# Weighting graph 1's rows ahead of the normalisation, and a new order of the engines' queues

### What is the reference?

```python
# layer 0: masked attention with the adjacency as bias
scores = q @ k.T / sqrt(16) + adj * W_e[h]      # 8 heads
x = _layernorm(x + (softmax(where(adj, scores, -inf)) @ v) @ W_o.T)
# layer 1: attention whose mask is (1 - adj) * -1e9, under a leaky relu
out = attn @ (x @ fc_w + fc_b)                  # 8 heads
x = _layernorm(x + sigmoid(out @ fp_w + fp_b + x))
```

### Which lines change?

For graph 1 the gather and the product with `wf` are exchanged. Before, each piece formed (one-hot x X1) x `wf`. Now the projection and the residual are multiplied by `wf` before mean and deviation are known: `y @ wf`, with `WS[:, 0:D] = W_o^T wf` as a product formed once on chip and `WS[:, D:2D]` minus the column sums of `wf`. Then the mean times the column sums is added (`less_means`), each row is scaled by its deviation (`weighted_rows`, giving XW), and the one-hot gathers XW directly into the bank of the row sums, of which tanh is taken. Graph 0 keeps its way. `W_o` itself is loaded beside its transpose (128 more columns in the late load). Two variances get their epsilon on VectorE rather than GpSimd. The queues of all five engines are put in a new order.

```diff
+            def fold_projection():
+                pe.wait_ge(norm_sb, 1)
+                for n, left in enumerate((wo, ones[:])):
+                    last = mm(M_BANK[2][:, n * D:(n + 1) * D], left, wf[:])
+                last.then_inc(weighted_ps, 1)
+            def project_weighted(r):
...
+                for t in range(TH_):
+                    i = half * TH_ + t
+                    mm(yw_bank[half][t], xT[1][:, i * P:(i + 1) * P], wf[:], t == 0 or half == 1, False)
+                pe.wait_ge(on_sb, r + 1)
+                for t in range(TH_):
+                    last = mm(yw_bank[half][t], ONT[:, t * P:(t + 1) * P], WS[:, 0:D], False, t == TH_ - 1 or half == 1)
+            def gather(p, js):
...
+                    pe.wait_ge(weighted[j], 1)
+                    for t in range(TH_):
+                        at = (half * TH_ + t) * P
+                        last = mm(sum_bank[p][:, at:at + P], RAW[1][:, half, j * HALF + t * P:j * HALF + t * P + P],
+                                  XW[:, j, :], j == 0 and t == 0, p == 1 and j == NT - 1 and t == TH_ - 1)
 TensorE's queue:
             scores_row(7)
             values_row(5)
-            fold_heads((4, 5))
-            fold_heads((6, 7))
+            outputs_to_rows(0, 0)
             scores(16)
             values_row(6)
-            fold_columns((7, 6, 5, 4))
-            fold_columns((3, 2, 1, 0))
             scores(17)
...
-            second_sums(1, 0)
             rows_in(2, 1)
-            second_sums(2, 1)
-            order_bad()
 ScalarE's queue:
+            one_hot(1, 0)
             exp(31)
-            gathered_out(0)
-            one_hot(1, 0)
+            gathered_out()
+            first_rows(2)
             outputs_out(3)
-            first_rows(2)
-            normed_out(3)
             one_hot(1, 1)
+            normed_out(3)
+            weighted_rows(2, (0, 1))
+            weighted_rows(3, (1,))
             sums_tanh(0)
-            gathered_out(1)
-            gathered_out(2)
             sums_tanh(1)
             sums_tanh(2)
 VectorE's queue:
-            normalise(3, (0,))
             first_stats(2)
             gaps_reached(dve)
+            less_means(2)
             gaps_needed(dve)
+            normalise(3, (0,))
+            normalise(3, (1,))
             gaps_met(dve)
-            normalise(3, (1,))
             weights_and_sums(dve)
             check_sums(dve)
             first_stats(3)
+            less_means(3)
+            weighted_rows(3, (0,))
             first_rows(3)
+            bad_out()
             second_rows(0)
-            bad_out()
             second_rows(1)
             second_rows(2)
 GpSimd's queue:
             masks_row(0)
             less_high(0)
+            masks_row(2)
             less_high(1)
-            masks_row(2)
             masks_row(3)
+            masks_row(1)
             low_part(0)
             low_part(1)
-            masks_row(1)
             fold_bias()
+            squares()
             masks_half(0)
-            squares()
+            masks_half(1)
             below_largest(0, 0)
```

More of the change, by code:

```diff
@@ L94, in gnn_kernel @@
         bf = sb("bf", [P, D])
+        WS = sb("WS", [P, 2 * D])
+        TW = sb("TW", [P, NT, D])
         FB = sb("FB", [P, H, D])
@@ L148, in gnn_kernel @@
         OUT = [rows_in_place(QM[b]) for b in range(B)]
-        GT = [QM[2], ATM[1][:, 0:N]]
+        GT = QM[2]
+        XW = ATM[1][:, 0:N].rearrange("p (t d) -> p t d", t=NT)
         RM = [sb("RM", [P, N]), QM[3]]
@@ L217, in gnn_kernel @@
         norm_sb = sem("norm_sb")
+        weighted_ps = sem("weighted_ps")
+        weighted_sb = sem("weighted_sb")
         roots = sem("roots")
@@ L258, in gnn_kernel @@
         y_mv = sem("y_mv")
+        yw_ps = sem("yw_ps")
+        less_mean = sem("less_mean")
+        weighted = [sem(f"weighted{t}") for t in range(NT)]
         y_rs = sem("y_rs")
@@ L835, in project_out @@
                 last.then_inc(y_ps, 1)
-            def gather(p, half, js):
-                b, halves = PIECES[p]
-                if js[0] == 0:
+            def fold_projection():
[4 more added lines that the diff above has]
+            def project_weighted(r):
+                half = ROWS[r][1]
+                if r == 2:
                     pe.wait_ge(biased, STEPS + 1)
-                if b == 1 and js == (TH_,):
-                    pe.wait_ge(x1_tile, 1)
-                else:
-                    pe.wait_ge(x1_sb, 2 * b + 1 + js[-1] // TH_)
-                pe.wait_ge(onehot, 2 * b + half + 1)
-                for j in js:
[L851 to L854, removed]
+                    pe.wait_ge(weighted_sb, 1)
+                else:
+                    pe.wait_ge(less_mean, 2)
+                for t in range(TH_):
[4 more added lines that the diff above has]
+                    last = mm(yw_bank[half][t], ONT[:, t * P:(t + 1) * P], WS[:, 0:D], False, t == TH_ - 1 or half == 1)
+                last.then_inc(yw_ps, 1)
+            def gather(p, js):
+                half = PIECES[p][1][0]
+                pe.wait_ge(onehot, 2 + half + 1)
+                for j in js:
+                    pe.wait_ge(weighted[j], 1)
[3 more added lines that the diff above has]
+                                  XW[:, j, :], j == 0 and t == 0, p == 1 and j == NT - 1 and t == TH_ - 1)
+                if p == 1 and js[-1] == NT - 1:
+                    last.then_inc(z_ps, 1)
             def gather_both(j):
@@ L863, in gather_both @@
                     pe.wait_ge(max_rows, 2)
-                last = mm(gather_bank[0], X1[0][:, j, :], RAW[0][:, j // 2, j % 2 * N:(j % 2 + 1) * N], j == 0, j == NT - 1)
+                last = mm(M_BANK[2], X1[0][:, j, :], RAW[0][:, j // 2, j % 2 * N:(j % 2 + 1) * N], j == 0, j == NT - 1)
                 if j == NT - 1:
@@ L875, in rows_in @@
                     pe.wait_ge(g_cols, 1)
-                mm(sum_bank[p][:, rows.start * P:rows.stop * P], ident[:], flat3(XB[b][:, rows, :]), True, False)
+                last = mm(sum_bank[p][:, rows.start * P:rows.stop * P], ident[:], flat3(XB[b][:, rows, :]), p == 0, p == 2)
+                if p == 2:
+                    last.then_inc(z_ps, 1)
             def second_sums(p, half):
@@ L882, in second_sums @@
                 for t in rows:
-                    last = mm(sum_bank[p][:, t * P:(t + 1) * P], GT[PIECES[p][0]][:, t * P:(t + 1) * P], wf[:], False, t == rows[-1])
+                    last = mm(sum_bank[p][:, t * P:(t + 1) * P], GT[:, t * P:(t + 1) * P], wf[:], False, t == rows[-1])
                 if half == PIECES[p][1][-1]:
@@ L965, in fast_tensor @@
             scores_row(2)
+            project_v(1, M_BANK[0])
             values_row(0)
             scores_row(3)
+            fold_heads((0, 1))
             values_row(1)
-            project_v(1, M_BANK[0])
             scores_row(4)
             values_row(2)
+            fold_heads((2, 3))
+            fold_heads((4, 5))
             scores_row(5)
+            fold_heads((6, 7))
+            fold_columns((7, 6, 5, 4))
             values_row(3)
             scores_row(6)
+            fold_columns((3, 2, 1, 0))
@@ L975, in fast_tensor @@
             values_row(4)
-            fold_heads((0, 1))
-            fold_heads((2, 3))
             scores_row(7)
             values_row(5)
-            fold_heads((4, 5))
-            fold_heads((6, 7))
+            outputs_to_rows(0, 0)
             scores(16)
             values_row(6)
-            fold_columns((7, 6, 5, 4))
-            fold_columns((3, 2, 1, 0))
             scores(17)
+            values_row(7)
+            scores(18)
+            outputs_to_rows(0, 1)
+            scores(19)
@@ L987, in fast_tensor @@
             largest_to_columns(0)
-            scores(18)
-            values_row(7)
-            scores(19)
             scores(20)
-            outputs_to_rows(0, 0)
-            outputs_to_rows(0, 1)
             norms()
+            normed_to_columns(0)
             scores(21)
+            outputs_to_rows(1, 0)
+            project_out(0)
+            scores(22)
+            outputs_to_rows(1, 1)
             values(0, (0, 1))
-            scores(22)
             scores(23)
-            normed_to_columns(0)
@@ L1000, in fast_tensor @@
             values(0, (2, 3))
-            project_out(0)
-            outputs_to_rows(1, 0)
-            outputs_to_rows(1, 1)
             scores(24)
             scores(25)
+            normed_to_columns(1)
+            fold_projection()
             values(1, (0, 1))
+            scores(26)
             values(1, (2, 3))
+            scores(27)
             largest_to_columns(1)
-            normed_to_columns(1)
-            scores(26)
-            gather_both(0)
-            scores(27)
-            outputs_to_rows(2, 0)
@@ L1014, in fast_tensor @@
-            outputs_to_rows(2, 1)
-            scores(28)
-            project_out(1)
+            project_out(1)
+            outputs_to_rows(2, 0)
+            scores(28)
+            outputs_to_rows(2, 1)
```

(133 more changed lines are left out.)

21 lines of the change are left out of this document (11 added, 10 removed).

### Where does the old version spend its time?

How to read it: one execution, slowest core, us unless ns; L and a number is a source line. 1 busy time by engine, 2 the same in 40 slices (tenths; PEclk the granted TensorE clock), 3 DMA queues, 4 the chain that set the end, 5 groups by cost and what they waited for, 6 DMA issues and landing times.

```text
span 87.9 us, 1560 instructions; the slowest of 8 cores (86.1 to 87.9 us)
## 1 busy us (share of the span) xinstructions
PE 67.4 (77%) x512; PEld 38.4 (44%) x512; DVE 69.6 (79%) x155; ACT 54.4 (62%) x80; POOL 56.7 (65%) x73
## 2 busy tenths in 40 slices
PE   5999795769945799999779959999989679970000
PEld 5842324215210253594535745764625476660000
DVE  3744939999999999959999999999988764958200
ACT  6014199886947666767799956991999352157000
POOL 6708369999998990007999579926968504677100
PEclk9999999999999999999999999999999999999955
DMA  2898999985967699940000000000000000000720
GB/s 23 260 247 216 330 287 285 338 321 209 371 203 168 142 221 191 325 153 0 0 0 0 0 0 7 4 0 4 0 0 7 4 0 0 0 0 0 181 61 19
DMA packets 6429, 10.06 MB, mean 114 GB/s; under 512 B 400, under 2 KB 3856, under 8 KB 6416
## 3 DMA queue, kind: packets, MB, share of 16 engines
q1 hardware_dynamic: 5888, 9.65, 37.7%
q10 hardware_dynamic: 528, 0.26, 1.0%
HBM read 7.81 MB, written 2.10 MB: 113 GB/s over the span
## 4 chain that ended last, share of the span: by engine, by line
POOL 35%; DVE 15%; issue 14%; ACT 11%; DMA 8%; POOLq 6%; SPq 1%; PE 1%; DVEq 1%
DVE TE L1318 12%; POOL ATM L1534 11%; DMA late_in<-late 8%; POOL RAW L1568 8%; ACT TE L1089 6%; POOL nrm L1606 3%; POOLq L1579 3%; POOL RES L1551 3%; POOL SPL L1556 3%; POOL RS L1575 3%; POOL ATM L1624 2%; POOLq L1574 2%; POOLq L1592 2%; ACT X L1098 1%; DVE TE L1340 1%
## 5 line engine op out<-in xcount | busy, mean ns | idle before, releaser
L1089 ACT ACTIVATE TE<-TE 128x1024 f32<-128x1024 f32 (+1 forms) x33 | 33.2, 1033 | 7.8 <-DVE TE L1318 6.2
L1340 DVE SCALAR_TENSOR_TENSOR TE<-ATM,early_in,scores 128x1024 f32<-128x1024 f32 (+1 forms) x17 | 19.8, 1210 | 1.1 <-PE scores L594 1.0
L1534 POOL TENSOR_TENSOR ATM<-RAW,ZB 128x512 f32<-128x512 f32 (+1 forms) x12 | 18.0, 1521 | 3.1 <-DVE ZB L1301 3.1
L1318 DVE SCALAR_TENSOR_TENSOR TE<-ATM,early_in,scores 128x512 f32<-128x512 f32 x24 | 16.3, 736 | 0.4 <-PE scores L717 0.4
L717 PE MATMUL scores<-QM,KF 32*128 32x512 f32 x64 | 9.1, 637 | 5.3 <-DVE TE L1318 5.2
L594 PE MATMUL scores<-QK 96*128 96x256 bf16 x64 | 9.4, 273 | 0.8 <-DVE TE L1340 0.6
L772 PE MATMUL outputs<-TE,V 128*32 128x256 f32 x128 | 8.2, 383 | 1.6 <-ACT OS L1082 0.9
L737 PE MATMUL outputs<-TE,V 128*32 128x512 f32 x64 | 8.5, 605 | 0.0
L594 PE MATMUL scores<-RAW,X 128*128 128x256 f32 (+1 forms) x24 | 8.2, 462 | 0.4 <-DVE X L1384 0.3
L594 PEld LDWEIGHTS scores<-QK 96*128 96x128 bf16 x64 | 5.6, 97 | 4.5 <-DVE TE L1340 2.5
L717 PEld LDWEIGHTS scores<-QM,KF 32*128 32x128 f32 x64 | 2.7, 183 | 9.2 <-DVE TE L1318 4.8
(11 more groups left out here) (147 smaller groups left out, 121.4 us busy)
## 6 DMA issues: line engine op xcount, KB each, us to landing
A<-adj SPq DMA_DIRECT2D x2, 1024.0 KB, 13.2
RAW<-adjT SPq DMA_DIRECT2D x3, 512.0 KB, 13.2
QK<-qk_parts SPq DMA_DIRECT2D x4, 384.0 KB, 5.8
fold_in<-folds SPq DMA_DIRECT2D x2, 512.0 KB, 11.0
qk_parts<-SPL SPq DMA_DIRECT2D x2, 384.0 KB, 3.5
RAW<-adjT SPq DMA_DIRECT2D x2, 256.0 KB, 5.4
qk_parts<-SPL SPq DMA_DIRECT2D x2, 256.0 KB, 3.3
early_in<-early SPq DMA_DIRECT2D x1, 388.0 KB, 3.7
```

The costliest lines, as they stand in the source:

```text
L1089: nc.scalar.activation(TE[s % RING][:, e * n:(e + 1) * n], TE[s % RING][:, e * n:(e + 1) * n], ACT.Exp).then_inc(exped, 1)
L1318: last = nc.vector.scalar_tensor_tensor(TE[k % RING][:, e * N:(e + 1) * N], edges, we[:, h:h + 1], scores_of(k)[:, e, :], ALU.mult, ALU.add)
L1340: nc.vector.scalar_tensor_tensor(TE[k % RING][:, e * n:(e + 1) * n], ATM[1][:, bass.ds(signs[h] + half * NT * HALF + e * n, n)], we[:, h:h ...
L1534: last = G_.tensor_tensor(ATM[b][:, to:to + n], RAW[b][:, half, a:a + n], ZB[b][:, half, a:a + n], op)
```

### What were the times without the change?

| what | value |
|---|---|
| time, median of 3 | 90.52 us (90.14 to 94.22) |
| time of the profiled execution | 90.31 us |
| span of its slowest core (first to last instruction) | 87.9 us |
| VectorE busy | 69.6 us (79%) |
| TensorE busy | 67.4 us (77%) |
| GpSimd busy | 56.7 us (65%) |
| ScalarE busy | 54.4 us (62%) |
| VectorE busy, 40 to 50 us | 9.90 of 10 us |
| VectorE busy, 75 to 80 us | 3.79 of 5 us |

### What happened to the run time?

New time over old: 0.9769, so faster.

| | before | changed |
|---|---|---|
| median of all its executions | 90.60 us (90.14 to 94.22, 10) | 89.92 us (88.18 to 92.91, 10) |
| ratio, 95% interval | 1 | 0.9769 (0.9715 to 0.9823) |
| time minus the longest of the eight spans | 2.4 us in the profiled execution, 2.5 to 3.4 in 21 later ones | 1.7 to 1.8 us in all 12 |
| median span of a core, profiled execution | 87.0 us | 85.9 us |

The ratio compares only executions in which no core was held up, 88.18 to 89.33 us for the changed kernel, while the medians contain all. By the ratio the gain is 0.0231 x 90.6 = 2.1 us.

The account below looks back on a forecast made before the run. VectorE was taken to bound the kernel until the last score step, then ScalarE trails. Terms of -0.9, -0.4, -0.9 and -0.7 us sum to -2.9 us from 90.52: 87.6 us, 8 times in 10 between 86.0 and 89.7.

Parts of the forecast that it names:

- The folds' hole: VectorE's 1.04 us hole before the bias at 39.86, scores behind 2.05 us of folding matmuls; folds go earlier: -0.9 us.
- ScalarE trails: After VectorE's last bias: statistics come a step earlier, but a 1.15 us one-hot and two copies delay ScalarE: -0.4 us.
- Normalisation ahead of the gap checks: Last rows on VectorE: normalised before the last gap checks, transposes ended at 68.90, reciprocal began at 70.05: -0.9 us.
- The tail: Graph 1's gathered sums skip copy and second product; tanh 1.5 to 2 us sooner, last power only about 0.7 us.
- The rival: Low parts, a mask row (2.3 us) later, miss first graph-1 scores; ScalarE keeps 1.6 us extra: 91.5 us; no own chance.

### Why was the prediction right, and why its sum was not?

The forecast was 87.6 us, faster, between 86.0 and 89.7; measured were 2.1 us less than before (ratio 0.9769, 0.9715 to 0.9823), 88.2 to 89.3 us in the executions compared. The direction and the range held. The sum of -2.9 us did not hold term by term.

**The main cause.** The gain has two sources. One is not work at all: about 1.0 us went of the time beyond the longest span (2.4 to 3.4 us before, 1.7 to 1.8 us changed), and with it a last packet of program code that was fetched there. With 8 VectorE instructions added to a path that is never taken, and nothing else, the kernel before went from 2.7 to 3.4 us beyond its longest span to 1.8 us, and from 91.24 to 89.22 us (0.9827, 0.9755 to 0.9900); the 0.6 us by which this ratio is more than 1.0 us stands in the longest spans of a few executions and is not explained. The other is the work: the median core's span fell by 1.1 us in the profiled executions (87.0 to 85.9 us), and by 1.3 us over all of them (87.2 to 85.9 us, those of before timed later).

How the second part divides between the new order of the queues and the exchange of gather and product, which gives the change its name, is only in part shown. The exchange alone in the old order made the kernel slower, 91.96 us (ratio 1.0157). Taken out of the changed kernel with nothing put in its place, the time was 91.24 us, no better than before; but the order left a hole of 1.21 us where its products had stood, and the first graph-1 bias came 0.8 us later, ahead of all that was edited. The new order without it, with the low parts early and a gather moved ahead, gave 87.37 us (0.9621), against 88.21 us (0.979) with the exchange and the low parts early. So the gain does not need the exchange, and the exchange without the order is a loss; up to the last power the exchange is worth about nothing, 70.9 us with it and 71.0 us without (row 0's bias to the last power, medians of the cores in one execution each).

**The folds' hole, -0.9 us.** The forecast took this from closing a hole of 1.04 us in VectorE's queue, where graph 1's second scores stood behind folding matmuls. The hole did close, yet the stretch of graph 1's biases stayed at 26.8 us, because the scores now waited 0.6 to 2.4 us for the stacked parts (graph 1's queries and keys in bfloat16 pieces, the low ones formed by GpSimd). With GpSimd's low parts put back ahead of the fourth mask row the stretch was 26.39 us, so the hole was worth 0.45 us. What brought VectorE forward was the first rows: 7.14 us for 8.11 from row 0 to row 2, where in the new order VectorE's two mask instructions no longer run beside GpSimd's subtractions all the time and take 1.3 us together for 2.1 (medians of the cores). That reason is read from the rows, no run isolates it.

**ScalarE trails, -0.4 us beyond that.** The forecast had the last exponential come 0.4 us sooner behind VectorE's last bias. That was mis-sized: it came 1.94 us after it, before 2.09, so 0.15 us.

**Normalisation ahead of the gap checks, -0.9 us.** The forecast let VectorE normalise the last rows ahead of its last checks, as their transposes had lain ready for over 1 us. The mechanism was right and its size nearly so: that move alone on the kernel before brought the normalisation 1.2 us forward and shortened the work up to the last power by 0.8 us (72.4 to 71.6), since checks still stand ahead of the last statistics; the time fell by 0.4 us (ratio 0.9955, 0.9916 to 0.9993). In the changed kernel the step to the last normalisation fell from 2.50 to 1.06 us, but the step before it took that back, as told below.

**The tail, -0.7 us.** The forecast had the tanh of graph 1's first half come 1.5 to 2 us sooner, without copy and second product, and the last power 0.7 us, as VectorE must serve three pieces in line. Counted from the start of the last statistics, that tanh came 0.6 us sooner (5.25 to 4.67 us) and the last power 0.4 us (9.32 to 8.92). The tanh was over-sized, because ScalarE still waits for TensorE's gathers there. On core 3 of the changed kernel:

```profile
76.36 0.38 ACT L1204 ACTIVATE ATM<-scores 128x256 f32<-128x256 f32 x1 [1.91 <-PE scores L603]
```

Behind it VectorE's line of pieces holds, as forecast.

**The step that failed.** The sum had nothing for what the exchange adds to TensorE ahead of the last products with V (the softmax weights times the values); it took ScalarE for the engine that trails there. The products with wf take 1.1 us, and the gather that gave way to them splits the products with V: 3.31 us from the last exponential to the outputs' copy, before 1.90. Those +1.4 us cancel the whole gain of the earlier normalisation: from the last exponential to the last normalisation it took 4.4 us before and 4.4 us changed, 3.2 us with the normalisation alone moved, and 3.7 us in the new order without the exchange and with the gather ahead. That the total still came near is luck: about 1.0 us of the 2.1 us lies beyond the span, in a term that was not in the sum.

**The rival, 91.5 us, if the low parts land late.** The low parts of graph 1's queries and keys are formed one mask row later on GpSimd, and could have come too late for the first scores that want them, for 2.3 us, with 1.6 us of ScalarE's on top. The condition came true in part, on every core: TensorE waited 0.6 to 2.4 us. With the low parts early the last bias ended 0.74 us sooner, so the price was 0.7 us rather than 2.3, and in the time it is hardly seen (88.38 to 88.21 us, medians of the executions in the ratios); 0.3 us went again behind the last power, in the transfers of the results. ScalarE did not lose its 1.6 us: its last exponential followed the last bias 0.15 us sooner than before.

From the last exponential into the tail the sequence is, in the changed kernel, TensorE's. The chain of waits of core 3 from 60 to 76 us:

```profile
64.44 0.53 ACT TE L1122
...
65.01 1.07 PE outputs L781 x16
66.08 1.05 PE scores L603 x2
...
67.35 1.00 PE outputs L781 x16
68.36 0.63 PE scores L603 x2
...
72.57 3.53 PE scores L603 x28
```

It does not leave TensorE from 65.01 to 76 us, so work added to TensorE there has no idle time to hide in. Before, TensorE waited 0.87 us for the last normalisation there.

### What carries over to other kernels?

An algebraic exchange that shortens the tail is paid for where its new work is put: here 0.5 us won in the tail stood against as much ahead of it; read which engine the chain runs through there, not only which engine waited before. An order tuned around an addition must be tuned again when the addition is taken out, or the comparison flatters it: taken out alone, the exchange left a hole of 1.21 us. A move that is worth 0.8 us in the work can show as 0.4 us in the time; look at the stretches and at all cores as well. And subtract the longest span from the time before explaining a difference of 1 us: what remains can depend on how long the program is, even in code that never runs.

### What did the runs show of the hardware?

**Code fetched after the end.** Before, and with the one normalisation moved, time minus longest span was 2.3 to 3.5 us, and on every core one packet of kind "instruction" started 1.5 to 2.6 us behind the end of the span. In the changed kernel, and in the five experiments whose VectorE programs, like its own, were 6 to 14 instructions longer, it was 1.7 to 1.9 us, and no packet of code started more than 0.8 us behind the span. The kernel before and the one with the 8 idle instructions differ behind the span in this packet alone; that VectorE's program is what decides on it follows from those 8 instructions, that its fetch is what the 1.0 us is spent on is inferred. The Trainium skill, Runtime: NRT & Kernel Launch, section "Instruction fetch mechanics", says that a taken branch to a target outside the pages at hand forces a DMA fetch before execution goes on. The trace agrees in so far as code arrives right behind VectorE's jump over the general path: on core 1 the jump is at 82.72 us and a packet starts at 82.89 us, with the longer path at 82.74 and 82.95 us. The packet that went away is another one. It starts at 89.43 us, 6.7 us after the jump, and which instruction asks for it stays open.

**A wait that costs twice.** On core 2 of the changed kernel TensorE was idle 2.38 us for the stacked parts, and the granted clock fell to 0.51 of full speed, about the 1.2 GHz level of 2.4 GHz, in the 2 us that followed:

```profile
34.00:36.00 2.00, 0.00 (x0) 0.00 (x0) 2.00 (x4) 1.52 (x2) 1.21 (x1) 1.00 1.07 229
36.00:38.00 2.00, 1.71 (x8) 0.63 (x12) 0.54 (x2) 0.59 (x1) 1.82 (x1) 0.51 0.91 267
38.00:40.00 2.00, 2.00 (x16) 0.54 (x12) 0.84 (x1) 0.00 (x0) 2.00 (x2) 0.64 0.88 294
```

(Windows of 2 us; columns: length, busy time of TensorE, its loads, VectorE, ScalarE, GpSimd, granted clock, DMA share, GB/s.) Eight products with V took 1.94 us from 37.25 us and 1.06 us from 39.80 us. On core 3, which waited 1.20 us, the clock stayed at 1.00 through these windows. The length of the wait does not decide alone: in the changed kernel with the exchange taken out core 2 waited 1.76 us and its clock fell as well,

```profile
38.00:40.00 2.00, 2.00 (x12) 0.63 (x12) 0.80 (x2) 0.00 (x0) 2.00 (x2) 0.50 0.87 168
```

while core 5 of that execution waited 2.12 us and stayed at 1.00. What decides is not shown by these runs.

**VectorE beside GpSimd.** The same two mask instructions (float32 to bfloat16, 128x512), core 3, before and changed:

```profile
11.81 2.46 POOL L1551 TENSOR_TENSOR RES<-RES,SPL 128x512 f32<-128x512 f32 x2 [2.85 <-ACT SPL L1055]
...
12.46 2.10 DVE L1301 TENSOR_SCALAR ZB<-RAW 128x512 bf16<-128x512 f32 x2 [0.58 <-DMA RAW<-adjT]
```

```profile
11.13 1.15 POOL L1631 TENSOR_TENSOR RES<-RES,SPL 128x512 f32<-128x512 f32 x1 [1.49 <-ACT SPL L1088]
...
12.53 0.76 DVE L1352 TENSOR_SCALAR ZB<-RAW 128x512 bf16<-128x512 f32 x2 [1.12 <-DMA RAW<-adjT]
...
13.03 2.38 POOL L1614 TENSOR_TENSOR ATM<-RAW,ZB 128x512 f32<-128x512 f32 x2 [0.75 <-DVE ZB L1352]
```

They took 2.10 us while GpSimd worked in its subtractions, and 0.76 us with GpSimd idle for most of them; over the cores the medians are 2.1 and 1.3 us. No run varied this alone.
